# Cross-attention and feed-forward on eight cores: TensorE's warm-up as products of a tile of ones instead of transposes, with three more inside the fold

## The diff under test

The sixteen transposes of the identity ahead of the list become sixteen products of a tile of ones with itself (128x128, float32): twelve in the loop and four as the first steps of TensorE's list. Three more such products are put between WH.0.0 and W.0.0 (two) and between W.0.0 and WH.0.1 (one). The ones lie in the first slot of the probabilities' buffer, which isn't used until much later, and VectorE writes them as its first instruction. TensorE waits for the identity just ahead of the first real transposes. All other steps keep their order on every engine.

```diff
--- before.py
+++ after.py
@@ -54,7 +54,7 @@
 
 
 
-WARM_UP = 16
+WARM_UP = 12
 
 
 LOADS = """
@@ -63,7 +63,7 @@
 """
 ORDER = {
     "tensor": """
-        WH.0.0 W.0.0 WH.0.1 W.0.1 WH.0.2 W.0.2 WH.0.3 W.0.3 XT.0.0 XT.0.1 K.0.0 K.0.1 K.0.2 K.0.3 W.1.0 W.1.1 W.1.2
+        HOLD.0.0 HOLD.0.1 HOLD.0.2 HOLD.0.3 WH.0.0 HOLD.0.4 HOLD.0.5 W.0.0 HOLD.0.6 WH.0.1 W.0.1 WH.0.2 W.0.2 WH.0.3 W.0.3 XT.0.0 XT.0.1 K.0.0 K.0.1 K.0.2 K.0.3 W.1.0 W.1.1 W.1.2
         W.1.3 KT.0.0 Q.0.0 Q.0.1 Q.0.2 XT.1.0 Q.0.3 S.0.0 XT.1.1 V.0.0 Q.1.0 Q.1.1 Q.1.2 S.0.1 Q.1.3 T.0.0 T.0.1
         T.0.2 T.0.3 XT.2.0 XT.2.1 T.0.4 T.0.5 S.1.0 Q.2.0 Q.2.1 T.0.6 T.0.7 X.0.0 Q.2.2 Q.2.3 X.0.1 S.1.1 O.0.0
         T.1.0 T.1.1 O.0.1 Z.0.0 S.2.0 T.1.2 T.1.3 T.1.4 T.1.5 F.0.0 T.1.6 T.1.7 XT.3.0 X.1.0 XT.3.1 X.1.1 S.2.1
@@ -198,6 +198,7 @@
         xn_t = [sb(f"xn_t{h}", [P, C, TOK], F32R) for h in (HI, LO)]
         q = [[sb(f"q{h}{i}", [P, C, TOK], F32R) for h in (HI, LO)] for i in range(2)]
         probs = sb("probs", [P, UNITS, SLOTS, KEYS])
+        ones = probs[:, 0, 0]
         zn_t_sb.append(sb("zn_t_lo", [P, SUB, C, P], F32R))
         neg_max, den, rden = (sb(n, [P, UNITS, SLOTS]) for n in ("neg_max", "den", "rden"))
         st1, mv1, ve1 = sb("st1", [P, SUB, 6]), sb("mv1", [P, SUB, 2]), sb("ve1", [P, SUB])
@@ -211,7 +212,7 @@
         in_w["ctx"] = [sem("in_ctx")]
         in_b = {n: sem(f"in_b{n}") for n in "qkvof"}
         x_in = [sem(f"x_in{t}") for t in range(TILES)]
-        ident_ready, constants_ready = sem("ident_ready"), sem("constants_ready")
+        ident_ready, constants_ready, ones_ready = sem("ident_ready"), sem("constants_ready"), sem("ones_ready")
 
         w_hi = {w: [sem(f"w_hi_{w}{k}") for k in range(len(in_w[w]))] for w in in_w}
         w_lo = {w: [sem(f"w_lo_{w}{k}") for k in range(len(in_w[w]))] for w in in_w if w not in WHOLE}
@@ -459,6 +460,8 @@
 
         @block.vector
         def _(dve):
+            nc.vector.memset(ones, 1.0).then_inc(ones_ready, 1)
+
             def fold_low(j, c):
                 w = ("w01", "wf")[j]
                 wait(dve, fold_hi, C, j, c)
@@ -562,9 +565,13 @@
 
         @block.tensor
         def _(pe):
-            pe.wait_ge(ident_ready, 2)
+            def hold(*_):
+
+                return nc.tensor.matmul(ps[:, KT_BANK, 0:P], ones, ones, start=True, stop=True)
+
+            pe.wait_ge(ones_ready, 1)
             for _ in range(WARM_UP):
-                nc.tensor.transpose(ps[:, KT_BANK, 0:P], ident[:], ident[:])
+                hold()
 
             def product(dst, lhs, rhs, passes=RHS_LOW_LAST, wait_low=None):
 
@@ -610,6 +617,7 @@
                 return chunk_product(ps[:, K_BANK], weight("ctx"), weight("wk"), k)
 
             def transpose_keys(*_):
+                pe.wait_ge(ident_ready, 2)
                 pe.wait_ge(k_biased, 1)
                 return transposes(ps[:, KT_BANK], keys_full)
 
@@ -643,6 +651,8 @@
                 return product(dst, weight_cols("w01", c), weight("w2"), LHS_LOW_LAST, lambda: pe.wait_ge(fold_lo, C))
 
             def transpose_xn(t, s):
+                if (t, s) == (0, 0):
+                    pe.wait_ge(ident_ready, 2)
                 dst = dense_bank("XT", t, s) if t else bank("XT", t, s)
                 pe.wait_ge(xn_done[s], t + 1)
                 return transposes(dst, xn[:, s])
@@ -716,7 +726,7 @@
                                lambda half, k: (hi, lo)[half]["wf"][:, k, cols], LHS_LOW_LAST,
                                lambda: wait(pe, zn_lo, SUB, t, s))
 
-            run = {"K": key_chunk, "KT": transpose_keys, "V": values, "WH": fold_high_halves, "W": fold,
+            run = {"HOLD": hold, "K": key_chunk, "KT": transpose_keys, "V": values, "WH": fold_high_halves, "W": fold,
                    "XT": transpose_xn, "Q": queries, "S": scores, "T": transpose_probs, "X": context, "O": project,
                    "Z": transpose_zn, "F": feed_forward}
             for name, t, n in steps_of("tensor"):
```

## The computation

```python
def _L0_xattn_ref(q, k, v, in_proj_weight, in_proj_bias, out_w, out_b):   # H, D = 16, 32
    w_q, w_k, w_v = jnp.split(in_proj_weight, 3, axis=0)
    b_q, b_k, b_v = jnp.split(in_proj_bias, 3, axis=0)
    qp = q @ w_q.T + b_q
    kp = k @ w_k.T + b_k
    vp = v @ w_v.T + b_v
    ...
    attn = jnp.einsum('bhtd,bhsd->bhts', qh, kh) * scale
    attn = jax.nn.softmax(attn, axis=-1)
    ctx = jnp.einsum('bhts,bhsd->bhtd', attn, vh)
    ctx = ctx.transpose(0, 2, 1, 3).reshape(bsz, t, H * D)
    out = ctx @ out_w.T + out_b
    return out

def _L0_ffn_ref(x, weight, aux_weight1, aux_weight2, bias):
    h = jnp.einsum('btc,cd->btd', x, weight)
    h = jnp.einsum('btc,cd->btd', h, aux_weight1)
    h = jnp.einsum('btc,cd->btd', h, aux_weight2)
    return jnp.tanh(h + bias)

x = x + _L0_xattn_ref(_layernorm(x, axis=-1), ctx_1024, ctx_1024, ...)
x = x + _L0_ffn_ref(_layernorm(x, axis=-1), ...)
```

## Baseline

| what | value |
|---|---|
| time, median of 3 | 157.54 us (157.46 to 157.77) |
| profiled execution, its own time | 158.32 us |
| its span, slowest core (core 3) | 156.5 us |
| spans of the eight cores | 154.2 to 156.5 us |
| TensorE busy | 145.7 us, 93% |
| VectorE, ScalarE, GpSimd busy | 113.6, 93.4, 77.6 us |
| bytes read and written in HBM | 10.75 MB, 2.10 MB |

### Its profile

The page is one execution under the profiler, slowest core; times in us unless marked ns, Lnnn a source line. Parts: engine busy times, 40 slices in busy tenths (PEclk is TensorE's granted clock), DMA queues, the critical chain, the costliest instruction groups (busy, mean ns, idle before and its releaser), DMA issues.

```text
span 156.5 us, 3485 instructions; the slowest of 8 cores (154.2 to 156.5 us)
## 1 busy us (share of the span) xinstructions
PE 145.7 (93%) x1240; PEld 122.8 (78%) x1240; DVE 113.6 (73%) x239; ACT 93.4 (60%) x349; POOL 77.6 (50%) x77
## 2 busy tenths in 40 slices
PE   6399998999999988999999999999998999999980
PEld 6278886889989977987888698898867886788870
DVE  0069749599999889977896697929637975777651
ACT  3404253655569598597969989383895935205121
POOL 1644330350442775956255799724951997143000
PEclk9999999999999999999999999999999999999999
DMA  4999999895000000000000001000010010100114
GB/s 144 221 280 337 325 327 322 265 332 198 2 6 0 4 0 0 4 0 0 6 0 0 2 4 66 7 2 0 4 67 0 4 67 0 67 0 4 67 67 134
DMA packets 6784, 13.06 MB, mean 83 GB/s; under 512 B 880, under 2 KB 1136, under 8 KB 6768
## 3 DMA queue, kind: packets, MB, share of 16 engines
q1 hardware_dynamic: 6768, 12.85, 25.7%
HBM read 10.75 MB, written 2.10 MB: 82 GB/s over the span
## 4 chain that ended last, share of the span: by engine, by line
PE 43%; ACT 6%; POOL 4%; DVE 3%; issue 2%; DMA 2%; DVEq 0%; POOLq 0%
PE ps L576 28%; PE ps L671 5%; PE ps L681 5%; ACT probs L419 4%; PE ps L692 4%; POOL x_sb L316 2%; PE ps L598 2%; DMA out_y<-work 2%; POOL work L328 1%; DVE ctx_o L496 1%; POOL probs L393 1%; DVE zn_t_lo L513 0%; DVE neg_max L487 0%; DVEq L545 0%; ACT ctx_o L427 0%
## 5 line engine op out<-in xcount | busy, mean ns | idle before, releaser
L419 ACT ACTIVATE probs<-ps,neg_max 128x128 f32<-128x128 f32 x128 | 45.3, 410 | 4.6 <-DVE neg_max L487 4.5
L393 POOL TENSOR_TENSOR probs<-probs,rden 128x512 f32<-128x512 f32 x32 | 33.4, 1061 | 22.4 <-DVE rden L492 22.3
L419 ACT ACTIVATION_READ_ACCUMULATOR probs<-ps,neg_max 128x1 f32 x128 | 32.0, 250 | 0.0
L487 DVE TENSOR_REDUCE neg_max<-ps 128x4 f32<-128x512 f32 x32 | 20.5, 679 | 1.0 <-PE ps L671 1.0
L576 PE MATMUL ps<-xn_t,wq_hi 128*128 128x256 f32 x128 | 19.7, 285 | 0.0
L576 PEld LDWEIGHTS ps<-xn_t,wq_hi 128*128 128x128 f32 x128 | 16.8, 188 | 0.7 <-DVE q L507 0.4
L576 PE MATMUL ps<-wo_hi,ctx_o 128*128 128x512 f32 x64 | 17.1, 396 | 0.2 <-ACT ctx_o L427 0.2
L681 PE MATMUL ps<-ident,probs 128*128 128x128 f32 x128 | 16.4, 275 | 0.7 <-DVE q L507 0.7
L681 PEld LDWEIGHTS ps<-ident,probs 128*128 128x128 f32 x128 | 14.3, 141 | 2.6 <-DVE q L507 1.1
L339 ACT COPY probs_t<-ps 128x512 f32<-128x512 f32 x14 | 8.0, 615 | 10.5 <-PE ps L681 10.4
L576 PEld LDWEIGHTS ps<-wo_hi,ctx_o 128*128 128x128 f32 x64 | 11.6, 188 | 2.7 <-issue 0.4
(11 more groups left out here) (108 smaller groups left out, 302.8 us busy)
## 6 DMA issues: line engine op xcount, KB each, us to landing
w_raw<-in_w SPq DMA_DIRECT2D x8, 256.0 KB, 9.2
x_sb<-in_x SPq DMA_DIRECT2D x4, 512.0 KB, 12.2
out_y<-work SPq DMA_DIRECT2D x7, 256.0 KB, 2.6
wk_raw<-in_wk_t SPq DMA_DIRECT2D x4, 256.0 KB, 9.2
w_raw<-in_w_t SPq DMA_DIRECT2D x4, 256.0 KB, 7.2
wq_raw<-in_wq_t SPq DMA_DIRECT2D x4, 256.0 KB, 11.2
wv_raw<-in_wv_t SPq DMA_DIRECT2D x4, 256.0 KB, 12.3
wo_raw<-in_wo_t SPq DMA_DIRECT2D x4, 256.0 KB, 12.9
```

Source lines behind the costliest of these rows:

```text
L393: nc.gpsimd.tensor_tensor(probs[:, n], probs[:, n], rden[:, n].unsqueeze(2).to_broadcast([P, SLOTS, KEYS]), ALU.mult).then_inc(norm_done, 1)
L419: last = nc.scalar.activation(probs[:, n, i], by_slot(ps[:, SCORE_BANKS[n % HG]])[:, i], ACT.Exp, bias=neg_max[:, n, i:i + 1], accum_out=d ...
L487: nc.vector.tensor_reduce(neg_max[:, n], by_slot(ps[:, SCORE_BANKS[n % HG]]), AX.X, ALU.max, negate=True).then_inc(max_done, 1)
```

## On the chip

Run time stayed within half a per cent, down by 0.44%.

The changed kernel took 157.19 us (median of 20 runs), the kernel before 157.79 us beside it; the ratio is 0.9956 with a 95% interval of 0.9935 to 0.9977, so it is faster by 0.6 to 0.7 us. Runs in which one half of the chip's cores was over 1% slower than the other at a lower granted clock are left out of every ratio. (One more kernel ran on a third chip, C. Which chip the first result comes from isn't known.) The forecast, 156.1 us from 157.54, was a ratio of 0.991.

A forecast was written before the change was run, and what follows sets the result against it. TensorE, busy for 93% of the span, was taken to bound the kernel. The fold was to end 1.8 us earlier, less 0.4 us for late data, leaving 1.4 us: 156.1 us, range 155.2 to 157.4.

The forecast's parts named there:

- the longer warm-up makes the fold start at full clock: Ahead of the fold: unbroken work from 0.9 us raises the clock between 4.4 and 6.2; fold starts at 7.6, 2.4 GHz.
- in the kernel before the fold itself pays for the rise of the clock: Fold's first 12 products run at 1.2 GHz after 2.40 us of idleness; at 2.4 GHz they save 2.5 us.
- three inserted products cost 0.75 us: In the fold's first groups: 3 x 0.25 us, part of it in what would be a wait for low halves.
- the fold ends 1.8 us earlier: End of the fold: 2.5 us saved on 12 products, less 0.75 us for three inserted ones, part of it in waits.
- 0.4 us go to data which now comes last: At the second fold and later: 0.4 us of the gain lost to data that comes last, leaving 1.4 us.
- The strongest way to the other side: Before the fold the clock stays low: fold held up 1.3 us, inserted products 1.5 us more, 160.3 us; chance of slower 0.08.

## Looking back

### Why the prediction was right in its direction and too large in its size

The changed kernel is faster by 0.44%, 157.19 us against 157.79 (ratio 0.9956, 0.9935 to 0.9977), and by 0.61% when measured again at another time, where 1.44 us, or 0.9%, had been forecast. By the profiles, the main cause is that TensorE gained 1.1 us in the fold in the mean of the cores, and not 1.8 us. Of this only 0.7 us reached the second fold (the product of the folded weight with the third): new waits for the low halves of the keys' weight took 0.25 us, and the fold began 0.12 us later.

- **That the longer warm-up makes the fold start at full clock: right.** The fold's first chunk with three inserted products took 3.47 us, where its 12 products alone had taken 5.29, and products of 512 columns stand 0.23 us apart from the first on. The warm-up ended at 6.3 to 7.8 us, where 7.0 had been forecast, and the fold began at 7.6 us in the mean, as forecast.
- **That in the kernel before the fold itself pays for the rise of the clock: right on the core it was read from, not on all.** On 12 of 24 cores in three profiles the clock had gone up before the fold, and on 11 of these it then fell back to 1.2 GHz. On one core the first four products ran at 2.4 GHz and the next ones at 1.2, until 12.2 us. The granted clock fell to 0.50 there, so that core could have shown it.
- **That this is the work of products in the place of transposes: not claimed, and not so.** With the same unbroken stretch made of transposes of the identity the kernel took 157.26 us beside the changed kernel's 157.21, a ratio of 0.9949 to the kernel before. The sixteen transposes before were done after 3.7 us of work and left TensorE idle for 1.0 to 3.4 us, while with longer work the clock rose 2.8 to 6.0 us after the first transpose and stayed up. The Trainium skill, page "TensorE: Matmul & The Clock Gate", section "What's actually happening", says that the warm-up is a matter of time and not of how many matmuls are issued; the trace agrees: products of ones, which stand 0.43 us apart at 1.2 GHz where transposes stand 0.21 us apart, had the clock up 3.0 to 6.2 us after the first.
- **That three inserted products cost 0.75 us: mis-sized.** With them left out the time was the same (155.70 against 155.67 us on the mean core), and the first chunk took 3.32 us instead of 3.47. They stand where TensorE would wait for a low half. They add 0.15 us there and bring nothing: the clock stayed high without them.
- **That the fold ends 1.8 us earlier: this is the step that failed.** It took one core for all eight. On that core the fold went from 13.56 to 11.77 us. The mean of the eight was 13.30 and 13.12 us in two profiles before, since on some cores the clock rose earlier or was up for the fold's first products before it fell, so there was 0.35 us less to win. And the fold takes 12.24 and 12.00 us after the change in the mean of the cores, not 11.75: on some cores it now waits for weights that arrive late or for their low halves, which takes 0.37 us. What was won is 1.09 us (13.21 to 12.12).
- **That 0.4 us go to data which now comes last: too little.** It was 0.62 us: 0.37 us went inside the fold, and 0.25 us between it and the second fold, which began 4.36 us after the first tile's transposes on all cores before and 4.61 us after them now. The fold began 0.12 us later in these profiles. Some 0.04 us of it is the longer warm-up, which was still running when the weights were there on two of sixteen cores and held the fold up by 0.3 us on each. The rest is within what the kernel before shows from one profile to the next, 7.26 and 7.66 us.

The sum of these is the main cause of the size. From the 1.81 us read on one core (13.56 less 11.75) it goes: 1.81 - 0.35 - 0.37 - 0.25 - 0.12 = 0.72 us by which the second fold starts earlier in the mean of the cores (24.31 against 25.03 us), and on a chip with full clock the mean core took 154.61 us against 155.28, 0.67 less. Whatever follows takes 129.6 to 131.3 us in both kernels, 0.1 us more in the mean after the change. These terms come from two profiles of each kernel, which differ from each other by 0.1 to 0.4 us in a term.

That the waits between the folds come from the feed, that is from the weights' arrival, casts and subtractions, is borne out by two runs. Without the four subtractions that make the low half of the keys' weight, TensorE's work being the same, the distance was 4.36 us on every core again, and the mean core took 154.22 us instead of 154.61. With 0.8 us more products in the fold it was 4.36 us too, and the second fold began only some 0.4 us later. But that last kernel's ratio (1.0009, on another chip) has the 0.8 us paid in full, within an uncertainty of half a microsecond. And a load moved ahead of the fold's last weights brought the wait to all eight cores of the changed kernel, and to three of the kernel before, without a cost in the times of cores 4 to 7, the only ones that can be compared. So the account by profiles stands, while how much a microsecond of either TensorE or feed is worth now is not settled.

**The strongest way to the other side**, that the clock would not rise before the fold, did not happen on any core of any profile. What went with the loss of the whole gain on one chip was not among the rivals: there the granted clock was 0.81 for stretches from 14 us on, in both kernels, and the slowest core was mostly one that was held there longest (157.4 us with a second such stretch of 15 us, 154.6 without). The ratio was 1.0001. The cores less affected did gain, 155.3 against 155.9 us. Whether the change itself prolongs these stretches is open.

### What to carry to other kernels

If TensorE's first real work waits for loads, keep it busy without a gap until that work can begin. Transposes and products served alike. 3.7 us of them left the clock low for a part of the fold on 23 of 24 cores, while 5.0 to 6.8 us had it up from the first product on all 64. More than that holds the work up: on one core the longer transposes went on until 7.9 us, while the weights had been there since 6.9 us. Before pricing the gain, read the stage on all cores and not on the slowest one, and look at how closely the casts and loads follow behind: here the list ahead of the second fold had too little to spare once TensorE was 1.1 us faster, and 0.25 us of waits came. And a time that is that of the slowest of eight cores can keep less of a gain than the mean core does, when a lower clock or a late load strikes single cores: on the chip that granted 0.81 the mean core gained 0.36 us and the slowest nothing.

### What the runs showed of the hardware

- The chip may grant 0.81 of the clock at one time and the full clock at another, with the same kernel: mean clocks of the cores mostly from 0.96 to 0.98 in one batch of runs, and mostly 0.99 to 1.00 in all others, one of them on the same chip. The Trainium skill, page "TensorE: Matmul & The Clock Gate", section "Seeing it yourself", tells of a peak-current limit of 13/16 of the clock once three cores of a die run dense matmuls, held while the load lasts. The 0.81 agrees; that it holds while the load lasts does not: here it came for stretches of 5 to 15 us with full clock behind them, and in the other batches, as busy, hardly at all.
- In the changed kernel and its variants the higher rate came 2.8 to 6.2 us after unbroken work began, at another time on each core. After 5.0 us of work or more, idle gaps of up to 2.0 us just ahead of the fold did not bring the clock down; after 3.7 us of work and gaps of 1.5 to 3.4 us it fell again, at 7.6 to 9.0 us, on 11 of the 12 cores that had it up.
- The row of the granted clock can mislead at the start: in the kernel before it reads 1.00 on core 3 from 0 us on, while products of 512 columns stand 0.44 us apart, which is 1.2 GHz. Only from the first change of level on do rates and row agree, as on core 1 from 4 to 12 us.
- On core 7 of the changed kernel a normalisation on VectorE took 1.55 us instead of 0.54 while GpSimd's subtraction ran beside it (18.93 to 20.22 us), and the list behind it held up the cast of the keys' last weight. The Trainium skill, page "SBUF — State Buffer", section "SBUF: two separate sides", says that the pair of ports which the two engines share is locked for a whole instruction by whichever starts first, where VectorE's instruction is of a kind that needs the pair. The trace agrees that the second to start is held up, here by 1.01 us of the 1.26 us in which both ran.
- The first weights' arrival varies by more than the change is worth: the fold's first product started between 6.2 and 8.5 us before and between 6.2 and 8.8 us after the change, with 180 to 230 GB/s moved from 4 to 8 us in the mean of the cores of a profile.
